# Mixture of experts in a four-layer kernel: norm, gates and mask rows by blocks of tokens, begun inside the attention before it

## What was changed

The roots, the norm and the memsets of the first eight tiles go into the last attention unit on VectorE (into a new buffer `xe`); their inverse root is found by three Newton rounds instead of ScalarE's Sqrt. After the attention only blocks 0 and 1 are transposed, and only block 0 is gated and masked ahead of the units. Block 1's gate products stand before the units too; the rest (mask rows of block 1, everything of blocks 2 and 3) is spread over units of the first blocks. The small tables of a later layer (`line_offsets`, `line_slopes`, `chain_steps`) and `cosine_columns` move from ahead of the units into units 4 to 7, the Sigmoid for them to before ScalarE's last emptying.

```diff
# memory
+        xe = lay(T // 2, D, to=0)
+        GATE_BANK = (4, 7, 6, 6)
+        EMASK_BANK = (5, 7, 6, 6)
# TensorE
             def experts():
-                pe.wait_ge(A1["acc_read"], A1["e0"] + 3 * 4 + 1)
-                keep_busy(0, 40)
-                norm_transposes(3)
-                pe.wait_ge(xnT_ready, NB * 4)
-                for t in range(T):
-                    i = mm(ps[:, 4, t * E1:(t + 1) * E1], tok(t), W["wg"][:], start=True, stop=True, skip_group_check=True)
-                i.then_inc(g_ps, 1)
+                def expert_transposes(b, bank):
+                    for t in range(b * TB, (b + 1) * TB):
+                        pe.wait_ge(xn_ready, XN_DVE[3] + t + 1)
+                        src = xe if t < T // 2 else xn
+                        i = tr(ps[:, bank, t % TB * P:(t % TB + 1) * P], src[:, t, :], ident[:])
+                    i.then_inc(xnT_ps, 1)
+                def gate_products(b):
+                    pe.wait_ge(xnT_ready, 3 * NB + b + 1)
+                    for i in range(TB):
+                        m = mm(ps[:, GATE_BANK[b], i * E1:(i + 1) * E1], tok(b * TB + i), W["wg"][:],
+                               start=True, stop=True, skip_group_check=True)
+                    m.then_inc(g_ps, 1)
+                def mask_rows(b):
+                    pe.wait_ge(emask_ready, b + 1)
+                    for i in range(TB):
+                        m = tr(ps[0:E1, EMASK_BANK[b], i * P:(i + 1) * P], emask[:, b * TB + i, :], ident[:])
+                    m.then_inc(emT_ps, 1)
...
+                done = A1["e0"] + 3 * 4
+                pe.wait_ge(A1["acc_read"], done + 1)
+                expert_transposes(0, 0)
+                pe.wait_ge(A1["acc_read"], done + 2)
+                expert_transposes(1, 2)
+                pe.wait_ge(A1["acc_read"], done + 4)
+                pe.wait_ge(A1["acc_copied"], done + 4)
+                keep_busy(6, 6)
+                gate_products(0)
                 up(0)
+                pe.wait_ge(xnT_ready, 3 * NB + 2)
                 up(1)
-                pe.wait_ge(emask_ready, 1)
-                for t in range(T):
-                    i = tr(ps[0:E1, 4 + t // 4, (t % 4) * P:(t % 4 + 1) * P], emask[:, t, :], ident[:])
...
-                pe.wait_ge(emT_ready, NB)
+                gate_products(1)
+                keep_busy(6, 4)
+                mask_rows(0)
+                pe.wait_ge(emT_ready, 1)
                 pe.wait_ge(w2e_loaded, 16)
                 for u in range(len(units)):
...
+                    if e == 1 and 0 < b < NB - 1:
...
+                        gate_products(b + 1)
+                    if e == 3 and b < NB - 1:
+                        mask_rows(b + 1)
+                    if b == 0 and e == 5:
+                        pe.wait_ge(emT_ready, 2)
+                        expert_transposes(2, 7)
+                    if b == 0 and e == 6:
+                        pe.wait_ge(o1_read, 1)
+                        expert_transposes(3, 6)
# ScalarE
+                if q == 2:
+                    A(sa[:, 0, :], W["alpha"][:], ACT.Sigmoid).then_inc(sa_ready, 1)
                 empty(a["heads"] * N // span - 1)
...
             def experts():
-                norm(3)
-                A(sa[:, 0, :], W["alpha"][:], ACT.Sigmoid).then_inc(sa_ready, 1)
+                expert_tokens(0, 0)
+                expert_tokens(1, 2)
                 for u in range(NB * E1):
                     e = u % E1
                     if u == 2:
-                        for b in range(NB):
...
+                        mask_rows(0)
...
+                    if e == 3 and b < NB - 1:
+                        mask_rows(b + 1)
+                    if b == 0 and e in (5, 6):
+                        expert_tokens(e - 3, 12 - e)
# VectorE, attention
+                        if q == 2 and n == 59:
+                            V.memset(gates[:, :, E1:], FILL)
+                            V.memset(top8, FILL)
+                            root(0, T // 2)
+                        if q == 2 and n in (60, 61):
+                            newton(0, T // 2, n - 59)
+                        if q == 2 and n in (62, 63):
+                            normalise(xe, range(4 * (n - 62), 4 * (n - 61)))
...
                 empty(last)
                 copies(last)
+                if q == 2:
+                    gating(0)
                 weigh(last)
                 both(last)
                 normalised(last)
# VectorE, experts (after the four additions of unit u = 8b + e)
+                    if e == 1 and b < NB - 1:
+                        gating(b + 1)
+                    if u == 0:
+                        din(moments(range(T // 2, T)))
+                    if u == 2:
+                        root(T // 2, T)
+                        newton(T // 2, T, 1)
+                    if u == 3:
+                        newton(T // 2, T, 2)
+                        normalise(xn, range(T // 2, 3 * T // 4))
+                    if u == 4:
+                        normalise(xn, range(3 * T // 4, T))
+                        line_offsets()
+                    if u == 5:
+                        line_slopes()
+                    if u == 6:
+                        chain_steps()
+                    if u == 7:
+                        cosine_columns()
```

More of the change, by code:

```diff
@@ L258, in build @@
         emask = lay(T, E1)
+        xe = lay(T // 2, D, to=0)
+        lay(4, 2, BLK, to=0)
+        lay(T, E1 + 6); lay(T, 8); lay(T, E1 + 6); lay(T, E1)
         emT = lay(N, parts=E1)
+        GATE_BANK = (4, 7, 6, 6)
+        EMASK_BANK = (5, 7, 6, 6)
         assert at[0] <= W2E_AT
@@ L298, in build @@
                        (2, 14): (8,), (2, 15): (9,)}
-        XN_DVE = [11 * q for q in range(5)] + [44 + T, 44 + 2 * T, 55 + 2 * T]
-        XN_ACT = [5 * q for q in range(5)] + [20, 20, 25]
-        ROOTS = [q + 1 for q in range(4)] + [4, 4, 5, 6]
+        XN_DVE = [11 * q for q in range(4)] + [33 + T, 33 + 2 * T, 33 + 3 * T, 44 + 3 * T]
+        XN_ACT = [0, 5, 10, 15, 15, 15, 15, 20]
+        ROOTS = [1, 2, 3, 3, 3, 3, 4, 5]
         cmp_ready = sem("cmp_ready"); cmp_used = sem("cmp_used")
@@ L897, in down @@
                     if e == 0:
+                        pe.wait_ge(emT_ready, b + 1)
+                        if b == 1:
+                            pe.wait_ge(xnT_ready, 3 * NB + 3)
                         if b >= 2:
@@ L912, in down @@
                     m.then_inc(o1_ps, 1)
+                done = A1["e0"] + 3 * 4
[7 more added lines that the diff above has]
+                gate_products(0)
                 up(0)
+                pe.wait_ge(xnT_ready, 3 * NB + 2)
                 up(1)
-                pe.wait_ge(emask_ready, 1)
-                for t in range(T):
-                    i = tr(ps[0:E1, 4 + t // 4, (t % 4) * P:(t % 4 + 1) * P], emask[:, t, :], ident[:])
-                    if t % 4 == 3:
-                        i.then_inc(emT_ps, 1)
-                pe.wait_ge(emT_ready, NB)
+                gate_products(1)
+                keep_busy(6, 4)
+                mask_rows(0)
+                pe.wait_ge(emT_ready, 1)
                 pe.wait_ge(w2e_loaded, 16)
@@ L927, in experts @@
                         key_rows(b - 2)
+                    if e == 1 and 0 < b < NB - 1:
+                        if b == 1:
+                            pe.wait_ge(xnT_ready, 3 * NB + 4)
+                        else:
+                            pe.wait_ge(o1_read, b * (E1 + 1) + 1)
+                        gate_products(b + 1)
[7 more added lines that the diff above has]
+                        expert_transposes(3, 6)
                     if b and e == 4:
+                        if b < NB - 1:
+                            pe.wait_ge(emT_ready, b + 2)
                         if b >= 2:
@@ L1422, in experts, with expert_tokens, mask_rows @@
             def experts():
-                norm(3)
-                A(sa[:, 0, :], W["alpha"][:], ACT.Sigmoid).then_inc(sa_ready, 1)
+                def expert_tokens(b, bank):
+                    act.wait_ge(xnT_ps, NB * 3 + b + 1)
+                    A(XT[:, b * BLK:(b + 1) * BLK], ps[:, bank, :], ACT.Copy).then_inc(xnT_ready, 1)
+                def mask_rows(b):
+                    act.wait_ge(emT_ps, b + 1)
+                    A(emT[:, b * BLK:(b + 1) * BLK], ps[0:E1, EMASK_BANK[b], :], ACT.Copy).then_inc(emT_ready, 1)
+                expert_tokens(0, 0)
+                expert_tokens(1, 2)
                 for u in range(NB * E1):
@@ L1427, in experts @@
                     if u == 2:
-                        for b in range(NB):
-                            act.wait_ge(emT_ps, b + 1)
-                            A(emT[:, b * BLK:(b + 1) * BLK], ps[0:E1, 4 + b, :], ACT.Copy).then_inc(emT_ready, 1)
+                        mask_rows(0)
                     if u >= 4:
@@ L1780, in _, with root, newton, normalise @@
             mamba()
+            def root(t0, t1):
+                v, r = lnv[:, 0, t0:t1], lnv[:, 2, t0:t1]
```

(59 more changed lines are left out.)

## The computation

```python
def _layernorm(x, axis=-1, eps=1e-05):
    m = jnp.mean(x, axis=axis, keepdims=True)
    v = jnp.var(x, axis=axis, keepdims=True)
    return (x - m) / jnp.sqrt(v + eps)

def _L1_gnn_ref(h, adj, W1, b1, W2, b2, W3, b3, a):      # two heads, C = 64
    ...
    e = jax.nn.leaky_relu(s1[:, None, :] + s2[None, :, :], ALPHA)
    e = jnp.where(adj[:, :, None] == 1, e, NEG)
    att = jax.nn.softmax(e, axis=1)
    h_prime = jnp.einsum('ijh,jhc->ihc', att, W3h)
    return h_prime.reshape(n, HEADS * C)

def _L1_ffn_ref(x, Wg, bg, W1, b1, W2, b2):              # E = 8, H = 256, K = 2
    gate_scores = x @ Wg + bg
    _, idx = jax.lax.top_k(gate_scores, K)
    mask = jax.nn.one_hot(idx, E, dtype=x.dtype).sum(axis=-2)
    ...
    h = jax.nn.gelu(jnp.einsum('td,edh->teh', xf, W1) + b1[None], approximate=False)
    y = jnp.einsum('teh,ehd->ted', h, W2) + b2[None]
    out = jnp.einsum('ted,te->td', y, mf)
    return out.reshape(Bv, Sv, Dv)

x = x + _L1_gnn_ref(_layernorm(x, axis=-1), adj, ...)
x = x + _L1_ffn_ref(_layernorm(x, axis=-1)[None], ...)
```

## Where the time went without the edit

| | before |
|---|---|
| median of 3 runs | 1477.81 us (1472.15 to 1479.79) |
| profiled execution | 1476.6 us, its span in the trace 1474.9 us |
| PE (TensorE) busy | 1259.4 us (85%) |
| DVE (VectorE) busy | 1250.3 us (85%) |
| ACT (ScalarE) busy | 992.8 us (67%) |
| PE busy and clock, 360 to 370 us | 6.59 us, 0.94 |
| PE busy and clock, 370 to 380 us | 9.31 us, 0.50 |
| PE busy and clock, 400 to 420 us | 20.00 us, 1.00 |

### One profiled run, no edit

The page is one execution under the profiler, slowest core; times in us unless marked ns, Lnnn a source line. Parts: engine busy times, 40 slices in busy tenths (PEclk is TensorE's granted clock), DMA queues, the critical chain, the costliest instruction groups (busy, mean ns, idle before and its releaser), DMA issues.

```text
span 1474.9 us, 18247 instructions
## 1 busy us (share of the span) xinstructions
PE 1259.4 (85%) x6592; PEld 680.4 (46%) x6592; DVE 1250.3 (85%) x2381; ACT 992.8 (67%) x1201; POOL 681.6 (46%) x264
## 2 busy tenths in 40 slices
PE   5879978788999899997998877787777789977995
PEld 4446567686777677775554311121111222212453
DVE  6877777887356767688888799999999999999998
ACT  2065347673434344444564799999999999999994
POOL 0006600000000000002400299999999999999995
PEclk9999999999899999999999999999999999999998
DMA  9600000000000000000000522232332322320001
GB/s 379 218 15 1 1 30 1 1 1 1 1 1 1 1 1 1 1 2 1 1 1 1 196 86 105 95 114 87 113 109 91 114 93 107 114 86 0 1 0 29
DMA packets 19792, 81.21 MB, mean 55 GB/s; under 512 B 5371, under 2 KB 9347, under 8 KB 10627
## 3 DMA queue, kind: packets, MB, share of 16 engines
q1 hardware_dynamic: 18838, 73.76, 14.0%
q10 hardware_dynamic: 864, 6.29, 1.0%
HBM read 76.47 MB, written 1.47 MB: 53 GB/s over the span
## 4 chain that ended last, share of the span: by engine, by line
issue 50%; DVE 24%; PE 19%; ACT 4%; DMA 1%; POOL 1%; DVEq 0%; ACTq 0%; POOLq 0%
DVE mask L2277 17%; PE ps L837 5%; PE ps L1177 3%; PE ps L637 1%; PE ps L1166 1%; PE ps L755 1%; PE ps L1084 1%; DMA arena<-in_adjT 1%; ACT w_w1e L1527 1%; PE ps L760 1%; PE ps L735 1%; PE ps L752 1%; DVE mask L1622 1%; PE ps L749 1%; DVE stats L1597 1%
## 5 line engine op out<-in xcount | busy, mean ns | idle before, releaser
L2277 DVE SCALAR_TENSOR_TENSOR mask<-ps,w_Wt,mask 128x1024 f32<-128x1024 f32 x426 | 508.1, 1277 | 1.5 <-PE ps L1071 1.5
L1510 ACT ACTIVATE ps<-ps,wstep 128x1024 f32<-128x1024 f32 x486 | 495.3, 1104 | 11.6 <-PE ps L1071 8.6
L1071 PE MATMUL ps<-arena,seld 96*128 96x512 bf16 x972 | 292.2, 386 | 76.2 <-ACT ps L1510 72.2
L547 POOL TENSOR_SCALAR arena<-arena,w_Wt 128x2048 f32<-128x2048 f32 x50 | 271.5, 5430 | 4.9
L510 POOL PARTITION_ALL_REDUCE arena<-arena x2 | 0.7, 371 | 501.3 <-DVE arena L1802 501.3
L837 PE MATMUL ps<-arena,xn 128*128 128x195 bf16 (+1 forms) x768 | 188.1, 280 | 29.8 <-DVE XT L1859 22.1
L1071 PEld LDWEIGHTS ps<-arena,seld 96*128 96x128 bf16 x972 | 65.3, 98 | 275.4 <-ACT ps L1510 248.5
L1071 PE MATMUL ps<-arena,selx 96*128 96x512 bf16 x544 | 164.1, 386 | 29.5 <-DVE mask L2277 26.3
L1384 ACT ACTIVATE xn<-arena 128x1024 bf16<-128x1024 f32 (+1 forms) x128 | 118.5, 933 | 62.1 <-PE ps L837 61.9
L837 PE MATMUL ps<-arena,XT 128*128 128x195 bf16 (+1 forms) x640 | 157.8, 287 | 0.0
L541 POOL TENSOR_TENSOR arena<-arena,mask 128x2048 f32<-128x2048 f32 x25 | 113.1, 4523 | 3.7
(11 more groups left out here) (414 smaller groups left out, 2304.2 us busy)
## 6 DMA issues: line engine op xcount, KB each, us to landing
mask<-dif_dram SPq DMA_DIRECT2D x25, 1024.0 KB, 4.7
xn<-dif_dram SPq DMA_DIRECT2D x13, 1024.0 KB, 4.7
arena<-dif_dram SPq DMA_DIRECT2D x13, 1024.0 KB, 4.6
arena<-in_adjT SPq DMA_DIRECT2D x10, 1024.0 KB, 8.4
arena<-in_adjT ACTq DMA_DIRECT2D x6, 1024.0 KB, 14.2
arena<-arena SPq DMA_DIRECT2D x12, 128.0 KB, 2.5
x<-in_x SPq DMA_DIRECT2D x1, 1024.0 KB, 7.7
w_w1e<-in_w1e SPq DMA_DIRECT2D x1, 1024.0 KB
```

The source lines that it names most:

```text
L547: pool.tensor_scalar(pool_max, pool_max, W["Wt"][:, 3, D - KP + k + 1:D - KP + k + 2], None, ALU.max).then_inc(pool_step_d, 1)
L1071: m = mm(ps[:, bank + b, :], sel.broadcast_to([3 * GF, P]), xg[:, g, c * BLK:(c + 1) * BLK], start=start, stop=True, skip_group_check=True)
L1510: A(state, state, ACT.Relu, bias=wstep[:, f, d + 1:d + 2]).then_inc(chain_act, 1)
L2277: V.scalar_tensor_tensor(dst, src, w, dst, ALU.add, ALU.max).then_inc(max_step, 1)
```

## A guess before measuring

TensorE's order was taken to set the pace: 18 us saved ahead of the units, 6.6 us coming back between them and 1 us of waiting for masks gave about -10.5, so 1467 us, between 1460 and 1473.

## Measured

Run time went down by 1.2%.

The kernel took 1460.03 us (median, 1458.05 to 1461.42) against 1477.74 us before (1472.15 to 1479.79): a ratio of 0.9884, 95% interval 0.9865 to 0.9903, or 17.7 us less. The profiled execution took 1459.73 us, its span is 1458.0 us against 1474.9 us.

The account below looks back on a forecast made before the run.

Parts of the forecast that it names:

- the saving ahead of the units: Between last attention product and first expert bias products: of 32.3 us about 14.5 stay in series, so 18 us are saved.
- The gate products of two blocks: Ahead of the units: gate products of two blocks stay in series, half of 6.99 us, so 3.5 us.
- The up products of two units: Ahead of the first bias products: these stay in series, 4 to 5.9 us depending on the clock.
- The transposes and copies of two blocks: Behind the attention, ahead of the units: these stay in series, about 2.5 us.
- the two groups of fillers and the mask rows: Ahead of the units: mask rows of one block and the fillers stay in series, about 1.5 us.
- what comes back: Between the units: moved gate products, transposes and mask rows cost their own duration on a full TensorE, 6.6 us in all.
- The gates of two blocks: Between the units: half of the gate products now stand there and cost 3.5 us.
- The transposes: Between the units: half of the transposes, 3.34 us in all, now stand there and cost 1.7 us.
- The mask rows: Between the units: three quarters of the mask rows, 1.91 us in all, now stand there and cost 1.4 us.
- the price in the attention: In the last attention unit: TensorE waits 1 us for the last masks.
- VectorE's added 5 us: In the last attention unit: VectorE gets some 5 us more work, most fitting into its idle 2.27 and 3.66 us.
- The way to the other side: Last attention unit and first block: late masks, slow clock and VectorE waits cost 8 us or more; end 1480 us; slower 0.04.

## Afterwards

### Why the prediction was right, and which terms were mis-sized

**The main cause.** The kernel ends 17.7 us earlier (1477.74 to 1460.03) because much less work stands in series between the attention's last product and the first expert unit: 11.0 us instead of 32.6, so 21.6 us are saved. Of these 4.0 us come back, as the work moved between the units lengthens them from 119.55 to 123.54 us on an engine that never waits there. 21.6 - 4.0 = 17.6 us.

Two parts make the gain. With the first norm put back behind the attention and all else as changed (the work by blocks alone), the kernel took 1466.66 us against 1477.36. With that norm inside the last attention unit and the other norm, the transposes, gates and mask rows back ahead of the units, it took 1476.28 us. Together they give more than the sum of both: 17.7 against 10.7 and 1.1 us by the medians, 17.6 against 10.2 and 4.1 us in the traces, from the last attention product to the end of the last up product. With the norm alone the first eight tiles were transposed at once, and TensorE went on to the other eight only 11 us later, since the first unit wanted the gates of all 16; only where it wants just block 0 does the early norm shorten the chain much.

The small tables and the Sigmoid, which the change moves too, have no run of their own. In the kernel before they had room: VectorE was idle 2.96 us behind the tables, and ScalarE 6.17 us behind the Sigmoid and its table loads, both waiting for TensorE.

**Right: direction and mechanism.** The prediction said that TensorE's order sets the pace, that what leaves the stretch ahead of the units counts one for one, and that what goes between the units costs its own length. The traces show all three: 17.6 us between these two landmarks, 17.7 us in the time. It forecast 1467 us in a range from 1460 to 1473. The measured 1460.03 us lies 0.03 us inside the edge, and single runs of the changed kernel spread from 1458.05 to 1461.42 us, so that it fell inside is luck: -10.5 us were forecast and -17.7 measured, and most of the terms below missed to the same side.

**Mis-sized: the saving ahead of the units.** Forecast were 14.5 us left in series and so 18 us saved; 11.0 us were left and 21.6 saved. The gate products of two blocks were priced at half of 6.99 us, 3.5 us, from a row taken while the granted clock was 0.50; at full clock two groups took 0.81 us each from start to start, 1.6 us in all. The up products of two units took 3.68 us, under the 4 to 5.9 forecast. The transposes didn't wait for all four emptied banks, which the sum counted with 2.0 us, but started 0.91 us behind the start of the last attention product, on the first bank read. The transposes and copies of two blocks held up the series for 1.6 us instead of 2.5. To the other side, the two groups of fillers and the mask rows took 1.1 + 0.9 + 0.6 us where 1.5 were counted.

**Mis-sized: what comes back.** Forecast were 6.6 us, measured 4.0. The gates of two blocks, again priced at half clock with 3.5 us, cost 2 x 0.81 us between the units. The transposes cost 0.48 and 0.44 us instead of 1.7; that price came from a row of 16 that started before VectorE had written all their tiles and ended at half clock. The mask rows cost 3 x 0.44 us, about as forecast. That sum is 3.9 us.

**Mechanism held, half the size: the price in the attention.** One microsecond was set down for TensorE waiting on masks. From 348 to 352 us TensorE was busy 3.55 of 4.00 us, against 4.00 before, and the trace names the wait: 0.45 us idle, ended by VectorE's mask. VectorE's added 5 us went mostly into time in which it had waited: 3.4 us of waits for ScalarE's masks are gone, and its wait for the last product is 1.0 us shorter. The way to the other side, with stalled masks, slow clock and waits for VectorE in the first block, came about only in this one stall: behind it the granted clock was 1.00 in every stretch read up to the first units, and in the units of the changed kernel the trace shows no wait of TensorE at all.

**The clock is a part, not the main cause.** In the kernel before TensorE ran at half clock from about 369 to 382 us. The changed kernel without its fillers ran its first up products partly at half clock (5.38 us instead of 3.68) and took 1459.89 us, as long as with them, since the fillers take as long as they save. By the Trainium skill (TensorE: Matmul & The Clock Gate, Terms) the penalty is the slow time times the share of pulses held back. The trace agrees: granted clocks of 0.78 and 0.80 over two stretches of 4 us make 0.88 + 0.80 = 1.7 us, and the products were 1.7 us slower.

What the half clock cost the kernel before as a whole no run shows, since in neither try, with 16 more fillers ahead (1477.83 us) and with fillers among the gate products as well (1478.26 us), did it stay up. The trace of the kernel before gives an estimate:

```profile
378.24 0.14 DVE L2060 MEMSET arena<- 128x96 f32 x1 [8.60 <-PE ps L880]
...
382.54 0.23 DVE L2072 TENSOR_SCALAR arena<-arena 128x128 f32<-128x128 f32 x1
```

VectorE's top-2 starts once the last gate product is done (378.24 us) and ends at 382.77 us, and the mask rows follow at 383.77. At full clock 32 gate products take 4 x 0.81 = 3.2 us instead of 6.99, so top-2 would end about 3.8 us earlier, near 379.0 us, and the up products earlier still. That is an estimate of some 4.7 us for the clock, of the 21.6 saved; the rest is work taken out of the series. In the forecast's error the clock weighs more than in the gain: of the 7.2 us by which the forecast fell short, 3.8 come from gate products priced at half clock that then ran at full clock.

### What to carry to other kernels

Where a stage's preparation covers all tokens but its first unit needs only one block, look at how long the engine that bounds the stage is held up by preparation: here 32.6 us, of which 21.6 could go. Moving a piece early pays only if its consumer no longer waits for the last piece: the early norm brought 1 us alone by the timed medians (4 by the trace) and about 7 us with gates and masks by blocks. Before you price moved work from a row, look at the granted clock of that row: TensorE's gate products cost 6.99 us for 32 at 0.50 and 0.95 us for 8 at 1.00 (0.81 from start to start).

### What the runs showed of the hardware

TensorE's granted clock can fall to 0.50 without a long idle time ahead of it. In the kernel before TensorE had idled 3.4 us some 2 us ahead of the fall. With that filled up, the clock still fell, at about 374 us, after 12.0 us of 512-column fillers, 16 transposes, 0.84 us of idle time and 1.5 us of gate products of 8 columns; the window from 374 to 376 us shows it at 0.50 with TensorE busy 2.00 of 2.00 us. With seven 512-column fillers among the gate products it fell at about the same place. With the early norm alone it fell at about 372 us, with no idle time above 0.7 us since the attention. In the changed kernel without fillers it fell at about 358 us, behind idle times of 0.66 and 0.55 us. The Trainium skill (TensorE: Matmul & The Clock Gate, What's actually happening) says that the clock gate follows how busy the array has been recently. The kernel with the first norm behind the attention and no fillers ahead of the transposes, where TensorE idled 7.68 us, agrees: the clock fell inside it, and was at 1.00 again from 366 us, some 5 us after the work began again at 360.80 us. The other falls can't be told from the busy time in the windows, and what brought them stays open.
